# Plain float32 products for the first unit, and reordered starts and ends of periods, in a decoder-layer kernel

### Which function is being tuned?

```python
# 1. attention: 16 heads of 128, window of 64 keys, rotary q and k
qkv = einsum('bnd,ed->bne', x, w_qkv); q, k, v = heads(split(qkv, 3))
q = q*cos + rotate_half(q)*sin;  k = k*cos + rotate_half(k)*sin
att = softmax(where(in_window, q @ k.T / sqrt(128), -inf))
x = layernorm(x + (att @ v) @ w_o.T)
# 2. cross term with ctx (4, 256, 128)
energy = (ctx @ Wq.T + bq) @ (ctx @ Wk.T + bk).T
x = layernorm(x + einsum('bln,bmn->blm', x, softmax(energy)))
# 3. feed-forward: dense plus LoRA experts, the best 2 of 8
cw = normalised top-2 of softmax(x @ gate_w.T)
t = einsum('bsh,erh->bser', x, A_w) * cw[..., None]
x = layernorm(x + x @ weight.T + 16 * einsum('bser,eor->bso', t, B_w))
```

### What does the change do?

It has these parts:

- Unit 0 of q and k is projected with plain float32 products from the staged weights and the loaded x, without a split; its weight comes in two halves. The lo part of x for the second half of the contraction is made on POOL. Unit 1 follows directly, and the four cross projections come after it.
- In periods 0 and 1 q and k of p+2 come ahead of the values, and two units of values are made in each; from period 2 on the values of p+2 are made in period p. Two early value tiles use bank_y.
- DVE does the cosine product of q ahead of the inverse sums, and in the listed periods its small work too.
- The rows of the dense weight, the identity added to it, and of the LoRA weight are centred once (DVE sums, POOL subtracts), so that the last normalisation needs no mean: `nshift` and its POOL steps go.
- The end is reordered: feed_forward(B1) and the LoRA transposes earlier, the last out_project in two halves with the transposes of T4 and T5 between them, ln3_sums(B1) ahead of head_low(31), gate comparisons of two tiles in one instruction, the exponentials of T67 ahead of the LoRA copies, and one output transfer issued by ACT.

```diff
             def keep_busy():
-                for _ in range(10):
+                for _ in range(8):
 def first_projections():
-    pe.wait_ge(hi_done[0], 1)
-    ... three passes over x_hi, x_lo, qk_hi, qk_lo
+    raw = stage[:, 0, :].rearrange("p (a k n) -> p a k n", a=2, k=KT)
+    for what, (dst, ready) in enumerate(((bank_q, q_ready), (bank_k, k_ready))):
+        pe.wait_ge(first_in[what], 16)
+        for k in range(KT):
+            pe.wait_ge(xT_in[k], 16)
+            mm = pe.matmul(dst[:, :], raw[:, what, k, :], x_first[:, k, :],
+                           start=(k == 0), stop=(k == KT - 1))
+        mm.then_inc(ready, 1)
+def second_projections():
+    pe.wait_ge(hi_done[1], 1); pe.wait_ge(xhi_done, KT); pe.wait_ge(xlo_done, KT)
+    for what, (dst, scaled, ready) in ...:
+        pe.wait_ge(scaled, 1)
+        ... hi products
+        pe.wait_ge(lo_done[1], 1)
+        ... lo products
...
             keep_busy()
             first_projections()
+            second_projections()
             for n in range(4):
                 cross_project(n)
-            q_project(1)
-            k_project(1)
             pe.wait_ge(mask_in, 32)
-            for p in range(UNITS - 2):
+            for p in range(2):
                 scores(p)
-                if p >= 1:
-                    bank_v_free(p - 1)
-                v_project(values_of(p))
+                if p == 1:
+                    bank_v_free(0)
+                q_project(p + 2)
+                k_project(p + 2)
+                v_project(2 * p)
+                if p == 1:
+                    transposes(0)
+                v_project(2 * p + 1)
+                between(p)
+                if p == 1:
+                    attend(0)
+            for p in range(2, UNITS - 2):
+                ... as before, with v_project(p + 2)
...
+            out_project(UNITS - 5)
             scores(UNITS - 1)
             attend(UNITS - 3)
-            out_project(UNITS - 5)
             transposes(UNITS - 2)
-            out_project(UNITS - 4)
+            feed_forward(B1)
             attend(UNITS - 2)
             transposes(UNITS - 1)
-            pe.wait_ge(v_copied, UNITS)
-            lora_transposes(B1)
-            out_project(UNITS - 3)
+            out_project(UNITS - 4)
             attend(UNITS - 1)
-            feed_forward(B1)
+            out_project(UNITS - 3)
             out_project(UNITS - 2)
-            out_project(UNITS - 1)
-            pe.wait_ge(x3_summed, end(B1))
+            out_project_half(UNITS - 1, 0)
             x1_transposes(T4)
             pe.wait_ge(masked_done, 2 * UNITS)
             x1_transposes(T5)
+            out_project_half(UNITS - 1, 1).then_inc(y_ready, 1)
+            cross_mix(T4)
...
         DVE, each period:
-                invert_sums(p)
-                between(p)
+                if p in LIGHT:
+                    between(p)
                 if p + 2 < UNITS:
-                    q_scale(p + 2)
-                    k_scale(p + 2)
+                    q_scale_cos(p + 2)
+                invert_sums(p)
+                if p not in LIGHT:
+                    between(p)
+                if p + 2 < UNITS:
+                    q_scale_sin(p + 2)
+                    k_scale(p + 2)
...
         ACT, periods 0 and 1: weight_high(p + 3) ahead of copy_values and normalise,
         copy_energy(0) behind normalise(0) and v_high(1)
-            copy_loraT(T4)
-            copy_loraT(T5)
             gate_exps(T67)
+            copy_loraT(T4)
+            copy_loraT(T5)
...
+            act.dma_start(out[:, T6[0]:end(T6), :], rows(T6)).then_inc(out_done, 16)
...
         POOL, end:
             inverse_std(2, T45)
-            shift(T45)
             inverse_std(2, T67)
-            shift(T6)
```

More of the change, by code:

```diff
@@ L97, in build @@
         nmean = sb("nmean", [P, BATCH, 2])
+        fsum = sb("fsum", [P, KT + 1])
+        nfmean = sb("nfmean", [P, KT + 1])
         stats = sb("stats", [P, TILES, 6])
@@ L180, in build @@
         xT_in = [sem(f"xT_in{k}") for k in range(KT)]
+        ctx2_in, first_in = sem("ctx2_in"), [sem(f"first_in{i}") for i in range(2)]
         piece_in = [sem(f"piece_in{i}") for i in range(4)]
@@ L222, in group, with split, has_piece @@
             return u // 2 % GROUPS
-        V_AT = {-1: 1, 1: 2, 2: 3, 3: 4, 4: 5, 6: 6, 7: 7}
+        V_AT = {-1: 1, 0: 2, 1: 3, 2: 4, 3: 5, 6: 6, 7: 7}
         def loads_vo(u):
             return half(u) == 0
+        def split(u):
+            return u // 2 + u % 2
+        def has_piece(p):
+            return p < BATCH or p in (9, 11, 13, 15) or 19 <= p <= 28
         def staged(piece):
@@ L248, in load_qk @@
             def load_qk(u):
-                wait(sp, lo_done[u % 2], u // 2)
+                if u == 2:
+                    sp.wait_ge(k_ready, 1)
+                else:
+                    wait(sp, lo_done[u % 2], split(u) - 1)
                 j = u % 2
@@ L265, in _ @@
             sp.dma_start(cross_w[:, :], cross_wT).then_inc(ctx_in, 16)
-            sp.dma_start(ctx_sb, ctx_T).then_inc(ctx_in, 16)
-            load_qk(1)
+            sp.dma_start(ctx_sb[:, 0:PAIR], ctx_T[:, 0:PAIR]).then_inc(ctx_in, 16)
+            load_v(0)
+            sp.dma_start(ctx_sb[:, PAIR:TOK], ctx_T[:, PAIR:TOK]).then_inc(ctx2_in, 16)
             sp.dma_start(mask[:, :], score_mask).then_inc(mask_in, 16)
             sp.dma_start(ident_pad[:, :], identity).then_inc(mask_in, 16)
-            load_v(0)
             load_qk(2)
@@ L276, in _ @@
             sp.dma_start(x_second, x_T[:, :, PAIR:2 * PAIR]).then_inc(xT2_in, 16)
+            load_v(2)
             for p in range(1, UNITS - 4):
@@ L316, in keep_busy @@
                 pe.wait_ge(zeroed, 1)
-                for _ in range(10):
+                for _ in range(8):
                     pe.matmul(bank_v[:, 0:P], average[:, :], average[:, :], start=True, stop=True)
             def first_projections():
-                pe.wait_ge(hi_done[0], 1)
[L322 to L326, removed]
+                raw = stage[:, 0, :].rearrange("p (a k n) -> p a k n", a=2, k=KT)
[7 more added lines that the diff above has]
+            def second_projections():
+                pe.wait_ge(hi_done[1], 1)
+                pe.wait_ge(xhi_done, KT)
+                pe.wait_ge(xlo_done, KT)
+                for what, (dst, scaled, ready) in enumerate(((bank_q, q_scaled, q_ready), (bank_k, k_scaled, k_ready))):
+                    pe.wait_ge(scaled, 1)
+                    for k in range(KT):
+                        for x in (x_hi, x_lo):
+                            pe.matmul(dst[:, :], qk_hi[:, 1, what, k, :], x[:, k, tokens(1)],
                                       start=(k == 0 and x is x_hi), stop=False)
-                pe.wait_ge(lo_done[0], 1)
-                for what, (dst, ready) in enumerate(((bank_q, q_ready), (bank_k, k_ready))):
+                    pe.wait_ge(lo_done[1], 1)
                     for k in range(KT):
-                        mm = pe.matmul(dst[:, :], qk_lo[:, 0, what, k, :], x_hi[:, k, tokens(0)],
+                        mm = pe.matmul(dst[:, :], qk_lo[:, 1, what, k, :], x_hi[:, k, tokens(1)],
                                        start=False, stop=(k == KT - 1))
@@ L335, in q_project @@
             def q_project(u):
-                pe.wait_ge(lo_done[u % 2], u // 2 + 1)
+                pe.wait_ge(lo_done[u % 2], split(u))
                 if u == HALF:
@@ L370, in v_project @@
                     pe.wait_ge(x2lo_done, 1)
-                wait(pe, v_copied, n)
+                if n in bank_vals or n == 0:
+                    pe.wait_ge(xproj_copied, 4 if n == 0 else 2)
+                else:
+                    wait(pe, v_copied, n)
                 (pair_values if n < 8 else four_values)(n).then_inc(v_ready, 1)
@@ L430, in out_project, with out_project_half @@
                 for m in range(2):
[L431 to L438, removed]
-                mm.then_inc(y_ready, 1)
+                    mm = out_project_half(u, m)
+                mm.then_inc(y_ready, 1)
+            def out_project_half(u, m):
+                g, b, pair = group(u), u % 2, u // 2 % 2
+                pe.wait_ge(head_done, 2 * (u // 2) + 2)
+                c = b * SEQ + m * P
+                for j in range(2):
+                    slot = 2 * pair + j
+                    rhs = [o_part(w, g)[:, j * DM:(j + 1) * DM] for w in (o_hi, o_lo)]
+                    mm = three_passes(bank_y[b][:, m * DM:(m + 1) * DM],
+                                      (head_hi[:, slot, c:c + P], head_lo[:, slot, c:c + P]), rhs,
+                                      g == 0 and m == 0 and j == 0, g == GROUPS - 1 and m == 1 and j == 1,
+                                      skip_group_check=True)
+                return mm
             def cross_project(n):
                 pe.wait_ge(ctx_in, 32)
+                if n >= 2:
+                    pe.wait_ge(ctx2_in, 16)
                 w, o = (xq_w, xk_w)[n % 2], (n // 2) * PAIR
@@ L492, in gates @@
```

(183 more changed lines are left out.)

47 lines of the change are left out of this document (23 added, 24 removed).

### What did one profiled run look like?

The page is one execution under the profiler, slowest core; times in us unless marked ns, Lnnn a source line. Parts: engine busy times, 40 slices in busy tenths (PEclk is TensorE's granted clock), DMA queues, the critical chain, the costliest instruction groups (busy, mean ns, idle before and its releaser), DMA issues.

```text
span 315.0 us, 6054 instructions
## 1 busy us (share of the span) xinstructions
PE 304.2 (97%) x1860; PEld 273.3 (87%) x1860; DVE 245.9 (78%) x847; ACT 214.5 (68%) x683; POOL 163.8 (52%) x164
## 2 busy tenths in 40 slices
PE   7989999999999999999999999999999999989992
PEld 6679888999998998898999998899899988989881
DVE  3798887878988888777778898878877897681673
ACT  3558777776778886776766656777665657677362
POOL 2646668686474656667674543434444550440223
PEclk9999999999999999999999999999999999999997
DMA  7552131242070212121010100011111100000001
GB/s 254 171 135 68 34 102 67 102 116 91 3 261 6 69 35 69 33 69 33 35 35 33 35 33 21 15 34 35 33 34 35 35 2 0 1 2 0 33 36 67
DMA packets 9807, 17.92 MB, mean 57 GB/s; under 512 B 1200, under 2 KB 2480, under 8 KB 9648
## 3 DMA queue, kind: packets, MB, share of 16 engines
q1 hardware_dynamic: 9632, 17.28, 17.4%
q10 hardware_dynamic: 144, 0.26, 0.2%
HBM read 16.49 MB, written 1.05 MB: 56 GB/s over the span
## 4 chain that ended last, share of the span: by engine, by line
PE 55%; DVE 5%; ACT 5%; issue 3%; POOL 2%; POOLq 0%; ACTq 0%; DVEq 0%
PE bank_y L302 9%; PE bank_q L302 7%; PE bank_v L302 7%; PE bank_k L302 7%; PE bank_o L414 4%; PE bank_s L384 4%; PE bank_o L416 3%; PE bank_s L382 3%; ACT probs L953 2%; PE bank_v L481 1%; PE bank_o L399 1%; PE bank_o L400 1%; PE bank_v L511 1%; DVE rope L673 1%; DVE rope L675 1%
## 5 line engine op out<-in xcount | busy, mean ns | idle before, releaser
L1171 POOL TENSOR_TENSOR qk_lo<-stage,qk_hi 128x512 fp32r<-128x512 f32 x32 | 41.3, 1289 | 114.0 <-ACT qk_hi L917 114.0
L953 ACT ACTIVATE probs<-masked,nmin 128x128 f32<-128x128 f32 x128 | 50.4, 395 | 62.5 <-issue 30.4
L686 DVE CUSTOM_DVE_ANT_0 masked<-bank_s,mask 64x128 f32<-64x128 f32 (+1 forms) x192 | 50.3, 287 | 1.4
L1187 POOL TENSOR_TENSOR qr<-rope 128x512 f32<-128x512 f32 x32 | 41.4, 1294 | 4.7 <-DVE rope L675 4.7
L1187 POOL TENSOR_TENSOR kr<-rope 128x512 f32<-128x512 f32 x32 | 41.4, 1295 | 3.2 <-DVE rope L675 3.2
L963 ACT ACTIVATE probs<-probs,rinv 128x128 f32<-128x128 f32 x128 | 40.8, 390 | 1.7 <-DVE rinv L707 1.2
L302 PE MATMUL bank_y<-o_hi,head_hi 128*128 128x256 f32 x128 | 36.7, 287 | 0.1
L302 PE MATMUL bank_y<-o_hi,head_lo 128*128 128x256 f32 x128 | 36.2, 283 | 0.0
L302 PE MATMUL bank_y<-o_lo,head_hi 128*128 128x256 f32 x128 | 36.1, 282 | 0.0
L302 PE MATMUL bank_v<-v_hi,x_hi 128*128 128x512 f32 (+1 forms) x80 | 31.9, 398 | 0.0
L384 PE MATMUL bank_s<-kr,qr 128*128 128x192 f32 x128 | 31.4, 327 | 0.0
(11 more groups left out here) (202 smaller groups left out, 864.5 us busy)
## 6 DMA issues: line engine op xcount, KB each, us to landing
stage<-w_qk_dram SPq DMA_DIRECT2D x31, 256.0 KB, 2.8
stage<-w_v_dram SPq DMA_DIRECT2D x8, 256.0 KB, 2.8
stage<-w_o_dram SPq DMA_DIRECT2D x8, 256.0 KB, 3.8
acc<-x_nat_dram SPq DMA_DIRECT2D x1, 1024.0 KB, 7.1
rope<-x_T_dram SPq DMA_DIRECT2D x2, 256.0 KB, 4.1
acc<-ctx_T_dram SPq DMA_DIRECT2D x1, 512.0 KB, 5.1
acc<-x_T_dram SPq DMA_DIRECT2D x1, 512.0 KB, 4.8
out_dram<-acc SPq DMA_DIRECT2D x2, 256.0 KB, 2.5
```

Source lines behind the costliest of these rows:

```text
L686: return dve.tensor_tensor_reduce(cols(masked[rows, b, o:o + S0]), scored, cols(mask[rows, o:o + S0]), -SCALE, 3e38, ALU.add, ALU.min, nmi ...
L953: last = act.activation(probs[:, u % 2, b, o], masked[:, b, o], ACT.Exp, bias=nmin[:, b, c:c + 1], scale=-1.0, accum_out=rsum[:, 2 * b + c ...
L1171: pool.tensor_tensor(qk_part(qk_lo, u), staged(u % 2), qk_part(qk_hi, u).bitcast(F32), ALU.subtract).then_inc(lo_done[u % 2], 1)
L1187: pool.tensor_tensor(dst[:, u % 2, :], rope[:, n, :], rope[:, n + 1, :], ALU.add).then_inc(rotated, 1)
```

### How long did it take before?

| what | value |
|---|---|
| time, median of 3 | 316.96 us |
| time of the profiled execution | 317.03 us |
| its span | 315.0 us |
| PE (TensorE matmul) busy | 304.2 us, 97% |
| DVE (VectorE) busy | 245.9 us, 78% |
| ACT (ScalarE) busy | 214.5 us, 68% |
| POOL (GpSimd) busy | 163.8 us, 52% |
| DMA, all 16 engines | 17.92 MB, 57 GB/s mean |

### What was expected?

TensorE was taken to bound the kernel, busy for all 40.00 us from 60 to 100 us. Start -0.6, middle +0.4 and end +2.0 us summed to 1.8 us faster, 315.2 us, range 313.5 to 316.6.

### Faster or slower?

The kernel now needs 0.56% more time.

The changed kernel takes 318.76 us (median of 4 runs, 318.71 to 318.88) against 316.95 us for the kernel before in the same session: ratio 1.0056, with a 95% interval of 1.0044 to 1.0069. The change makes it slower by 1.8 us.

A forecast was written before the change was run, and what follows sets the result against it.

The forecast's parts named there:

- Raw products start 0.7 us sooner and cost 0.7 us more: Start: float32 products need only the loads, beginning about 0.7 us sooner; four cost 0.7 us more than fp32r passes.
- Unit 1 directly behind waits 1.2 us for the banks: Start: unit 1 waits an estimated 1.2 us for unit 0's banks to be scaled; before, some 0.55 us was lost.
- The idle time of 18 to 20 us goes: Start: TensorE's idle 0.84 us there vanishes, as q and k come first with weights long split.
- In period 1 TensorE loses 1 us to the energy copy: Period 1: TensorE waits for the energy copy, which ScalarE does after other work; an estimated 1 us lost.
- That was all that was lost in periods 0 to 2: Periods 0 to 2: the sum counted only the estimated 1 us wait for the energy copy in period 1.
- the strongest way to the other side: Rival: crowded ScalarE in periods 0 to 2 stalls TensorE 3 us more, gates hide nothing: about 317.8 us; slower overall 0.08.
- The start loses 0.6 us: Start as a whole: gains and losses before the middle net about -0.6 us, a loss.
- The middle wins 0.4 us near 278 us: Middle: doing the cosine product first gives DVE slack, winning perhaps 0.4 us around 278 us.
- The end wins 2.0 us: End: T6 wait filled 0.4 us, gate chain 0.6, shifts 0.85, output transfer 0.2; together 2.0 us.
- The stretch with the gates behind it: End: with T67's exponentials earlier and comparisons joined, the gate chain is about 0.6 us shorter.
- The two shifts: End: two GpSimd shifts of 0.50 and 0.33 us on the last chain vanish, winning 0.85 us.
- The output transfer on a second queue: End: issuing the output transfer on a second queue gives perhaps 0.2 us.

### Why was the prediction wrong?

The forecast was 315.2 us, faster by 1.8 us; measured were 318.76 us, slower by 1.8 us. **The main cause is the order of ScalarE's work, and the place of one wait of TensorE, in periods 1 and 2.** (Period p begins with the scores of unit p.) There TensorE stood idle for 1.05, 0.89 and 1.47 us, waiting for the energy copy, the copy of the transposed probabilities and the value weight of group 2. With that order and that wait alone put right, and everything else of the change kept, the kernel took 316.07 us, 2.69 us less; with the wait alone put right it took 317.59 us, so 1.17 us belong to the wait and 1.52 us to the order. Gaps are counted here by starts: the distance from one product's start to the next, less the usual step.

- *Raw products start 0.7 us sooner and cost 0.7 us more.* Right in the main. They begin at 4.64 us instead of 5.52, and a pair of records still comes every 0.86 us, but they also waited 0.37 us for the second half of x, which was not in the sum. Unit 0 is done 0.5 us sooner than before.
- *Unit 1 directly behind waits 1.2 us for the banks.* The mechanism was right and the size too small: 1.62 + 0.57 = 2.19 us. VectorE could not scale q when it was ready: the last of its products, begun at 6.39 us, ends at about 7.0 us, but the sine table, issued at 2.10 us, landed only at 7.9 us, behind which the first scaling began at 7.92 us. With the cross projections put between the two units the kernel won 0.75 us, so the place of unit 1 costs that much; late tables or not was not tried alone.
- *The idle time of 18 to 20 us goes.* Right: TensorE has no gap between 17.11 and 25.8 us.
- *In period 1 TensorE loses 1 us to the energy copy.* Right: 1.05 us. Moving the wait alone gave 1.17 us.
- *That was all that was lost in periods 0 to 2.* **This is the step that failed.** ScalarE's order was followed up to the energy copy of unit 0 and no further. Two more stalls of the same kind followed, 0.89 us for the transposed probabilities behind the second value copy and 1.47 us for the value weight. Both are readable from the program: one engine's queue, what each entry waits for, and who waits for it. They had been named, as the strongest way to the other side with 3 us, but not worked out and not in the sum.
- *The start loses 0.6 us.* It lost 3.2 us: the scores of unit 0 begin 1.87 us later, and up to those of unit 8, where both kernels have done the same work, another 1.32 us are lost. The terms as they stood (0.7 - 0.7 - 1.2 + 0.55 + 0.84 - 1.0) give a loss of 0.8 us and not 0.6. The rival was added up wrongly too: 3 us more of stalls and gates that hide nothing (0.6 us) come to 318.8 us, where 317.8 us was written.
- *The middle wins 0.4 us near 278 us, as the cosine product first gives VectorE slack.* Wrong in its mechanism. The wait of 0.93 us there, in front of the scores of unit 31 and for VectorE's masking, is gone, but because a second output projection now stands ahead of those scores: VectorE's masking of unit 30 begins 2.11 us behind the scores of unit 30, against 2.00 us before. As the traces show it, the cosine product first cost time instead: the period of unit 28 takes 11.04 us instead of 10.78. In period 27 VectorE waits 2.40 us for q with the inverse sums and the gate comparisons queued behind that product, where the kernel before did them meanwhile; it comes to the head's remainder 3.29 us behind the scores of unit 28 instead of 2.32, and TensorE's transposes wait for that, 0.21 us. This is read from the traces; the order of VectorE alone was not put back. From the scores of unit 8 to those of unit 28 the new order leaves the time as it was, 173.56 against 173.52 us, since TensorE has no long wait there in either kernel.
- *The end wins 2.0 us.* Measured are 1.6 us behind the scores of unit 30. From them to the last low-rank product 0.8 us are won, although the wait of 0.93 us near 278 us and the one of 0.47 us on T6, the third of the four last row tiles, are both gone: 1.40 us of waits went and 0.63 us were won up to the mixing product of T5, with no single new gap over 0.15 us between. The stretch with the gates behind it gave 0.16 us against 0.6 forecast. The two shifts gave 0.75 us, near the 0.85 us forecast: the last normalisation ends at 313.96 us instead of 312.02, 1.94 us behind, where the last product began 2.69 us behind. The output transfer on a second queue gave nothing against 0.2 us forecast: from that end to the end of the span it is 2.9 us (316.9 - 313.96) now and 3.0 us (315.0 - 312.02) before.

The lines behind the two readings of the middle are these, the first from the kernel before, the other two from the kernel after:

```profile
278.99 0.46 PE L382 MATMUL bank_s<-kr,qr 128*128 128x128 f32 x2 [0.77 <-DVE nmin L686]
256.85 0.69 DVE L717 TENSOR_TENSOR rope<-bank_q,cosT 128x512 f32<-128x512 f32 x1 [2.40 <-PE bank_q L317]
262.62 0.69 DVE L770 TENSOR_TENSOR head_lo<-bank_o,head_hi 128x512 fp32r<-128x512 f32 x1
```

The last part of the chain of waits in the kernel after (start us, us, what) shows what is left when the shifts are gone, sums to spread to normalisation:

```profile
312.16 0.19 DVE moments L805
312.35 0.07 issue
312.42 0.20 POOL spread L1278
312.63 0.02 issue
312.67 0.07 issue
312.73 0.72 POOLq L43
313.46 0.03 issue
313.48 0.48 DVE acc L840
```

The 0.72 us put to "POOLq L43" is the power function (0.69 us, begun at 312.76); no shift follows it. In the kernel before, 0.50 us of shifts stood in front of the last spread and another shift behind the power, so that ScalarE's last normalisation began at 311.46 us although the power had ended at 311.06:

```profile
311.46 0.56 ACT L1004 ACTIVATE acc<-bank_y,nshift,rstd 128x256 f32<-128x256 f32 x1 [0.58 <-POOL nshift L1224]
```

On the last transfer: the Trainium skill, Trainium Kernel Development and Optimization, section "Key Constraints", says that transfers issued from several engines share the same 16 DMA engines, and that this saves only the issue time. The trace agrees: the last two transfers are issued 0.02 us apart now and 0.38 us before, but the last one takes 2.5 us from issue to landing instead of 2.2, and the end is 2.9 against 3.0 us.

### What carries over to other kernels?

When work is brought forward on the bounding engine, walk the queue of every helper engine to the end of the changed stretch, not to the first stall: for each entry, when is its input ready, and who waits behind it. A helper that is 60 to 70% busy can still hold everything up; here the same pieces in another order were worth 1.5 us. VectorE's cosine product shows the same on a smaller scale: moved ahead of the inverse sums and the gate comparisons, it left VectorE idle for 2.40 us in period 27 with these queued behind it. And put a wait for a buffer directly in front of the instruction that writes it, not in front of a whole group: one such wait, two statements too early, cost 1.2 us.

### What did the runs show of the hardware that was not expected?

A 128 KB load issued at 2.10 us was in use only at 7.92 us: it took 5.8 us to land. In the kernel before, the same load, issued at the same time, took 4.2 us. At that time (5 to 10 us) the DMA engines' busy share was 0.99 and they moved 338 GB/s, against 378 GB/s in the kernel before. The change also issues the 256 KB weight of unit 1 at 1.65 us from ScalarE's queue, ahead of the table, where it came behind it before; that this delayed the table is likely but was not tried alone. VectorE's line in the kernel after shows the wait:

```profile
7.92 0.69 DVE L717 TENSOR_TENSOR rope<-bank_q,cosT 128x512 f32<-128x512 f32 x1 [1.91 <-DMA sinT<-rope_sin_dram]
```

With q ready at about 7.0 us, this load put off the scaling of the first unit, and with it the second unit's start, by about 0.9 us (an estimate from these two times).
